# Second attention block: its row maxima start beside product 10 of the projection instead of product 8

## The chip, the cores and the metric

The kernel runs on one core of a Trainium2 chip. The metric is the device time of one execution in microseconds (us); the kernel before takes 1562.39 us, the median of three runs (1559.79 to 1567.15).

## The reference, cut to what matters

The program is two transformer layers in fp32 on 1024 rows of 512 features. The change touches the attention of the second layer: one sequence of 1024 rows, 32 heads of 16 features:

```python
qkv = x @ attn_qkvw + attn_qkvb
qkv = qkv.reshape(B, S, 3, HEADS, hd)                # HEADS = 32, hd = 16, S = 1024
scores = jnp.einsum('bhqd,bhkd->bhqk', q, k) * scale
probs = jax.nn.softmax(scores, axis=-1)              # needs the maximum of each row of scores
ctx = jnp.einsum('bhqk,bhkd->bhqd', probs, v)
return ctx @ attn_ow + attn_ob
```

Before it stand the first layer (another attention and a feed-forward block), behind it the output projection, a quantized linear layer and the norms.

## The kernel before, in words

Every fp32 matrix product with a long sum is made of three matmuls of a "high" and a "low" part, so one **product** of the query/key/value projection (128 x 512 outputs, 512 features, line 1450) is 12 matmuls of 512 columns in four steps of three. There are 24 products: 16 for queries and keys, then 8 for values. Products 0 and 1 are interleaved with the norm before; the main loop of TensorE runs products 2 to 23. Four PSUM banks take the products in turn, so product n needs the bank that ScalarE has emptied of product n - 4.

ScalarE takes a query/key product out of PSUM (`take_upper`, lines 1462 and 1466), GpSimd makes its low part (line 1479), and SyncE stores both parts to a scratch array in HBM (line 1493). From there they are read back as **stacks** (line 1796): for each group of four heads 16 features of query or key, high and low, stand under each other on 48 partitions, twice (from partitions 0 and 64). SyncE's queue is an order written by hand: stores of products 0 to 3, half of the stacks of group 0 (ScalarE's queue issues the other half), a wait until these have landed, stores of products 4 to 15 with the stacks of group 1 between them, and then the stacks of group 2 and all that follows.

The softmax needs row maxima before it can exponentiate. The kernel has 8 groups of heads with 64 **maxima** each, 512 in all: a maximum is one matmul of scores (48 rows, 512 columns, line 1931) into one of three ring banks, and one reduction of it on VectorE (line 2025), after which the bank is free. Every 32 maxima VectorE joins the halves (line 2034) and transposes them (line 2040), and SyncE writes them as a 49th row under the query stack. So the second computation of the scores (line 1948) already has the maximum taken off.

The first maxima stand between the matmuls of the products: two after step 0, two after steps 1 and 2, two after step 3. The rest stand in the 128 **units** of the second loop. A unit is four score matmuls (line 1948), two exponentials on ScalarE (line 1995) and four mixing matmuls, eight rows in the trace, for the unit before (line 1963). Where the maxima stand is set by three small functions: `maxima_beside` for the products, `maxima_at` and `maxima_before` for the units. The maxima that are left after the products are spread evenly over units 0 to 115; the last of them stands at the start of unit 116, and the units behind it have none. Within a unit with four maxima one stands first, two stand between the pairs of score matmuls, and one stands ahead of the mixing; a unit with three lacks the last of these.

The very first maximum waits for the stacks of group 0 to have landed (`stacks_in`), and every maximum from the fourth on waits until VectorE has taken the one three places before it.

Of the kernel before, what the change touches and what calls it, by code (L numbers as in the profile page):

```python
# [1727 lines left out]
def mha_heads(nc, io, scratch, later, shares, products, place, finish):  # L1728

    with ExitStack() as ctx:  # L1730
# [6 lines left out]
        HALF_MAX = 4 * NT  # L1737
        NMAX = NHALF * HALF_MAX
        TOTAL = NMAX * GROUPS
        FROM = 8  # L1740
        FIRST = 6 * (products.COUNT - FROM)
        AHEAD, INVERTED = 4, 6
        STACK_DMAS = 12
# [41 lines left out]
        def maxima_beside(n, part):  # L1785

            return max(6 * (n - FROM) + 2 * (part + 1), 0)

# [281 lines left out]
def two_layers(nc, io, out_dram):  # L2070
    with ExitStack() as ctx:
# [10 lines left out]
        with ExitStack() as first:  # L2082
# [20 lines left out]
            with ExitStack() as layer:  # L2103
# [59 lines left out]
                def finish(ctx, banks, started):  # L2163

                    return mha_tail(nc, ctx, ident, x, later, shares, out_dram, at, banks, started)

                mha_heads(nc, io, scratch, later, shares, products, place, finish)


# [60 lines left out]
```

How the kernel before makes its waits and increments, by code:

```python
def wait(engine, semaphore, value):  # L60
    if isinstance(value, int) and value <= 0:
        return
    engine.wait_ge(semaphore, value)
# [57 lines left out]
        @block.tensor  # L122
        def _(pe):
            def transposes(t):
                pe.wait_ge(h_ready, t + 1)
                wait(pe, ht_used, t - 1)
                for k in range(ND):
                    last = nc.tensor.transpose(pt[t % 2][:, k, :], hn[:, t % 2, k * P:(k + 1) * P], ident[:])
                last.then_inc(ht_ready, 1)
            for t in range(NT):
                if project is not None:
                    wait(pe, y_used, t - 1)
                    project(pe, t, py[t % 2]).then_inc(y_ready, 1)
                if hT is not None and t:
                    transposes(t - 1)
            if following is not None:
                pe.wait_ge(ht_used, NT // 2)
                for n in range(2):
                    following.product(pe, n, range(ND))
            if hT is not None:
                transposes(NT - 1)
# [1 line left out]
        @block.scalar  # L144
# [2 lines left out]
            if scalar_work is not None:  # L147
                scalar_work(act, 0)
                scalar_work(act, 1)
            for t in range(NT):
                while n < min(norms * (t + 1) + ahead, norms * NT):
                    act.wait_ge(var_ready, n + 1)
                    nc.scalar.activation(std[:, n % 2:n % 2 + 1], mv[:, n % 2, 1:2], ACT.Sqrt,
                                         bias=eps[:, 0:1]).then_inc(std_ready, 1)
```

## Time and profile before

| | us |
|---|---|
| median of three runs | 1562.39 |
| the profiled execution | 1565.31 |
| its span | 1563.5 |
| VectorE's maxima (L2025), 512 of 682 ns | 322.9 |
| TensorE's weight load for a maximum waited for VectorE (L1931), 254 times | 151.6 |
| TensorE waited for the stacks of group 0 | 4.9 |

The first layer and the norms take the time up to about 1073 us, products 0 to 23 that up to about 1180 us, the units that up to about 1494 us, and the output projection with what follows the rest. A matmul's duration in the rows includes its way through the array; consecutive matmuls overlap, so a stretch is read by the starts of its first and its next instruction. The weight loads (PEld) overlap with matmuls.

### The profile page before, as it was taken

The page shows a single profiled execution, that of the slowest core. Times are in us where ns is not written, and L with a number is a line of the kernel's source. Part 1 is how long each engine was busy: PE and PEld are TensorE (multiplying, and loading weights), DVE is VectorE, ACT ScalarE, POOL GpSimd, SP SyncE. Part 2 cuts the span into 40 slices and gives each one's busy share as a digit, 9 for nine tenths or more (in the row PEclk, how much of TensorE's full clock was granted, in tenths as well). Part 3 has the DMA queues.
Part 4 walks back from the last instruction along what each step waited for, and adds up shares of the span by engine and source line. Part 5 has one row for each costly group of instructions (what it writes and reads, how often), then busy time and mean ns, then how long its engine had stood idle before and what let it go on. Part 6 is the DMA issues. An engine that isn't in the chain of part 4 may idle for free. (4 is left out here: it accounts for less than half of the span.)

```text
span 1563.5 us, 22437 instructions
## 1 busy us (share of the span) xinstructions
PE 1468.4 (94%) x8030; PEld 969.9 (62%) x8030; DVE 1009.9 (65%) x1965; ACT 821.3 (53%) x1487; POOL 292.1 (19%) x276
## 2 busy tenths in 40 slices
PE   6866999999999999999979999899899999999998
PEld 4654677776766777776867888787554333333355
DVE  5753666666666666764654343364588999999546
ACT  4324666666666666653212222222316888888854
POOL 1772111111111211100000000001420243433131
PEclk9986999999999999999989999999999999999999
DMA  4143122221221211115412111104840444430001
GB/s 142 55 163 110 45 72 95 71 72 65 68 69 65 72 65 65 48 35 197 156 61 81 61 61 41 54 1 149 189 82 5 69 83 82 83 64 22 16 12 54
DMA packets 65522, 117.23 MB, mean 75 GB/s; under 512 B 14670, under 2 KB 34766, under 8 KB 64126
## 3 DMA queue, kind: packets, MB, share of 16 engines
q1 hardware_dynamic: 65060, 114.90, 25.2%
q10 hardware_dynamic: 288, 0.79, 0.3%
q8 instruction: 65, 1.06, 0.3%
q14 instruction: 45, 0.37, 0.1%
q0 software_dynamic: 64, 0.11, 0.0%
HBM read 82.78 MB, written 29.66 MB: 72 GB/s over the span
## 5 line engine op out<-in xcount | busy, mean ns | idle before, releaser
L2025 DVE TENSOR_REDUCE ah_minus_half<-ah_ring 128x1 f32<-128x512 f32 x512 | 322.9, 682 | 55.2 <-PE ah_ring L1931 51.7
L995 DVE CUSTOM_DVE_ANT_0 mh_score<-mh_score,mh_mask 128x128 f32<-128x128 f32 (+7 forms) x256 | 195.9, 765 | 181.0 <-PE mh_score L806 181.0
L1995 ACT ACTIVATE ah_probs<-ah_score 128x1024 f32<-128x1024 f32 x256 | 247.8, 1024 | 54.6 <-PE ah_score L1948 54.1
L916 ACT ACTIVATE mh_probs<-mh_score,mh_minus_max 128x128 f32<-128x128 f32 (+7 forms) x256 | 189.8, 742 | 39.9 <-DVE mh_minus_max L995 35.9
L1931 PE MATMUL ah_ring<-ah_k_stack,ah_q_stack 48*128 48x512 f32 x512 | 172.2, 454 | 10.1 <-DMA ah_k_stack<-qk_scratch 4.9
L1931 PEld LDWEIGHTS ah_ring<-ah_k_stack,ah_q_stack 48*128 48x128 f32 x512 | 77.9, 185 | 163.7 <-DVE ah_minus_half L2025 151.6
L1070 POOL TENSOR_TENSOR h_lo<-mh_pe,h_hi 64x512 fp32r<-64x512 f32 x64 | 81.8, 1279 | 458.9 <-ACT h_hi L902 455.3
L804 PE MATMUL mh_score<-shared,h_hi 128*128 128x512 f32 (+3 forms) x384 | 152.0, 396 | 3.0 <-ACT mh_probs L916 2.9
L1948 PE MATMUL ah_score<-ah_q_stack,ah_k_stack 49*128 49x512 f32 x512 | 151.3, 438 | 1.7 <-ACT ah_probs L1995 1.3
L1963 PE MATMUL ah_mix<-ah_probs,ah_v 128*32 128x512 f32 x1024 | 137.2, 608 | 0.6 <-ACT ah_probs L1995 0.6
L806 PE MATMUL mh_score<-shared,h_lo 128*128 128x512 f32 (+3 forms) x384 | 133.0, 346 | 0.0
L805 PE MATMUL mh_score<-shared,h_hi 128*128 128x512 f32 (+3 forms) x384 | 131.9, 343 | 0.0
L815 PE MATMUL mh_turn<-ident,mh_probs 128*128 128x128 f32 x672 | 107.7, 277 | 6.5 <-DVE mh_high_turned L1004 6.2
L804 PEld LDWEIGHTS mh_score<-shared,h_hi 128*128 128x128 f32 x384 | 73.1, 190 | 60.4 <-ACT mh_probs L916 36.8
L926 ACT COPY mh_high_turned<-mh_turn 128x128 f32<-128x128 f32 (+3 forms) x128 | 54.7, 427 | 98.3 <-PE mh_turn L820 98.3
L841 PE MATMUL mh_mix<-mh_high_turned,ck 128*64 128x512 f32 (+3 forms) x512 | 102.8, 524 | 0.0
L815 PEld LDWEIGHTS mh_turn<-ident,mh_probs 128*128 128x128 f32 x672 | 75.9, 141 | 27.4 <-issue 23.0
L1004 DVE COPY mh_high_turned<-mh_turn 128x512 f32<-128x512 f32 x128 | 88.0, 688 | 3.1 <-PE mh_turn L815 1.6
L1356 DVE TENSOR_TENSOR d<-x,ff_up 128x512 f32<-128x512 f32 x28 | 19.3, 689 | 101.3 <-PE ff_up L1309 101.3
L820 PE MATMUL mh_turn<-ident,mh_probs 128*128 128x128 f32 x480 | 84.0, 273 | 0.0
L1948 PEld LDWEIGHTS ah_score<-ah_q_stack,ah_k_stack 49*128 49x128 f32 x512 | 71.8, 185 | 19.6 <-ACT ah_probs L1995 13.5
L1330 ACT ACTIVATE x<-ff_gate 128x512 f32<-128x512 f32 x28 | 16.8, 599 | 126.8 <-PE ff_gate L1309 126.8
(238 smaller groups left out, 2869.5 us busy)
## 6 DMA issues: line engine op xcount, KB each, us to landing
mh_w<-in_w_pairs SPq DMA_DIRECT2D x16, 896.0 KB, 5.5
x<-in_w_inner SPq DMA_DIRECT2D x14, 768.0 KB, 4.1
pe_scratch<-fr_pe_out SPq DMA_DIRECT2D x4, 2048.0 KB, 6.6
mh_pe<-pe_scratch SPq DMA_DIRECT2D x16, 512.0 KB, 4.0
mh_spread<-inverse_scratch SPq DMA_DIRECT2D x64, 128.0 KB, 2.9
a_scratch<-mh_mixed SPq DMA_DIRECT2D x32, 256.0 KB, 2.4
x<-a_scratch SPq DMA_DIRECT2D x8, 1024.0 KB, 6.2
qk_scratch<-ai_ring SPq DMA_DIRECT2D x32, 256.0 KB, 2.8
```

Of the source, the lines that this page charges most:

```text
L804: nc.tensor.matmul(out, q_hi[:, i % 2, e, q], m["kt_hi"][e][:, k], start=True, stop=False)
L805: nc.tensor.matmul(out, q_hi[:, i % 2, e, q], m["kt_lo"][e][:, k], start=False, stop=False)
L806: last = nc.tensor.matmul(out, q_lo[:, i % 2, e, q], m["kt_hi"][e][:, k], start=False, stop=True)
L815: last = nc.tensor.transpose(turn_ps[0][:, j, :], probs[:, s % 2, j * P:(j + 1) * P], ident[:])
L841: last = nc.tensor.matmul(mix_ps[e * CR:(e + 1) * CR, q0:BANK], m["ck"][:, j, 0:CR], high_turned[:, j, e, q0:BANK], start=j == 0, stop=j = ...
L916: nc.scalar.activation(probs[:, s % 2, 0:width], score_ps[s % 2][:, base:base + width], ACT.Exp, bias=minus_max[:, s % 4:s % 4 + 1], scale ...
L995: nc.vector.tensor_tensor_reduce(out=scores, in0=scores, in1=mask[:, S - width:S], scale=-1.0, scalar=3e38, op0=ALU.add, op1=ALU.min, accu ...
L1931: return nc.tensor.matmul(ring[:, m % 3, :], q_stack[a][stack_rows(p, PARTS), c, t * P:(t + 1) * P], k_stack[a][stack_rows(p, PARTS), c, h ...
L1948: last = nc.tensor.matmul(score_ps[c][:, p, :], k_stack[a][rows, c, j * P:(j + 1) * P], q_stack[a][rows, c, half * BANK:(half + 1) * BANK] ...
L1963: last = nc.tensor.matmul(mix_ps[rows, :], v[j][:, 4 * g * 2 * HD + 32 * head:4 * g * 2 * HD + 32 * head + 32], probs[:, 2 * (u % 2) + c, ...
L1995: nc.scalar.activation(probs[:, 2 * (u % 2) + c, :], score_ps[c][:].rearrange("p e n -> p (e n)"), ACT.Exp, scale=MHA_SCALE).then_inc(prob ...
L2025: nc.vector.reduce_max(minus_half[:, m:m + 1], ring[:, m % 3, :], AX.X, negate=True).then_inc(max_taken, 1)
```

## The change

One constant is changed: maxima begin at product 10 instead of product 8.

```diff
@@ mha_heads @@
         TOTAL = NMAX * GROUPS
-        FROM = 8
+        FROM = 10
         FIRST = 6 * (products.COUNT - FROM)
         AHEAD, INVERTED = 4, 6
```

`FIRST`, the number of maxima beside products, goes from 6 x 16 = 96 to 6 x 14 = 84, and the units carry 428 instead of 416. `maxima_at` spreads these over the same 116 units: before 68 units have four maxima and 48 have three, now 80 have four and 36 have three.

On TensorE, at products 8 and 9 (the names `ai_w_hi_10965` and `10964` are the high weights of queries and keys, `ah_ring` is the ring of maxima), the kernel before has, from the last step of product 8 to the first of product 9:

```order
L1931 MATMUL ah_ring<-ah_k_stack_11696,ah_q_stack_11693 128x512 x2
L1450 MATMUL ah_score<-h_hi,ai_w_hi_10965 128x512
L1450 MATMUL ah_score<-h_lo,ai_w_hi_10965 128x512
L1450 MATMUL ah_score<-h_hi,ai_w_lo_10968 128x512
L1931 MATMUL ah_ring<-ah_k_stack_11696,ah_q_stack_11693 128x512 x2
L1450 MATMUL ah_score<-h_hi,ai_w_hi_10964 128x512
L1450 MATMUL ah_score<-h_lo,ai_w_hi_10964 128x512
L1450 MATMUL ah_score<-h_hi,ai_w_lo_10967 128x512
L1931 MATMUL ah_ring<-ah_k_stack_11696,ah_q_stack_11693 128x512 x2
```

The changed kernel has there only the matmuls of the products:

```order
L1450 MATMUL ah_score<-h_hi,ai_w_hi_10965 128x512
L1450 MATMUL ah_score<-h_lo,ai_w_hi_10965 128x512
L1450 MATMUL ah_score<-h_hi,ai_w_lo_10968 128x512
L1450 MATMUL ah_score<-h_hi,ai_w_hi_10964 128x512
L1450 MATMUL ah_score<-h_lo,ai_w_hi_10964 128x512
L1450 MATMUL ah_score<-h_hi,ai_w_lo_10967 128x512
```

Six pairs of maxima are gone from these two products; the first pair now stands behind step 0 of product 10. In the third unit of the second loop (`ah_v_11700` holds the values that the mixing there reads) a piece of the difference is:

```order
 L1931 MATMUL ah_ring<-ah_k_stack_11697,ah_q_stack_11694 128x512 x2
 L1948 MATMUL ah_score<-ah_q_stack_11693,ah_k_stack_11696 128x512 x2
+L1931 MATMUL ah_ring<-ah_k_stack_11697,ah_q_stack_11694 128x512
 L1963 MATMUL ah_mix<-ah_probs,ah_v_11700 32x512 x4
 L1931 MATMUL ah_ring<-ah_k_stack_11697,ah_q_stack_11694 128x512
```

A unit that had three maxima has a fourth ahead of its mixing; there are 12 more such units than before. ScalarE, GpSimd and SyncE issue the same instructions in the same order, and VectorE only joins, transposes and inverts beside other maxima.

## Rows read from the trace of the kernel before

**Rows 1.** The page's part 1: busy time, share of the span, instructions of each engine.
```profile
PE 1468.4 (94%) x8030; PEld 969.9 (62%) x8030; DVE 1009.9 (65%) x1965; ACT 821.3 (53%) x1487; POOL 292.1 (19%) x276
```

**Rows 2.** Stretches: length, busy us and count of each engine, granted clock, DMA share, GB/s.
```profile
1097.68:1103.39 5.71, 0.84 (x4) 0.38 (x2) 0.00 (x0) 1.55 (x3) 5.04 (x4) 0.91 0.73 99
1103.39:1109.68 6.29, 6.29 (x15) 3.41 (x16) 2.58 (x4) 0.32 (x1) 0.00 (x0) 0.54 0.92 240
1109.68:1114.37 4.69, 4.69 (x21) 2.58 (x19) 3.81 (x6) 1.78 (x4) 2.58 (x2) 1.00 1.00 183
1114.37:1180.34 65.97, 65.72 (x254) 36.08 (x252) 54.62 (x90) 14.79 (x26) 17.67 (x21) 1.00 0.47 108
1184.60:1188.14 3.54, 3.54 (x16) 1.31 (x15) 2.03 (x4) 1.19 (x2) 0.00 (x0) 0.57 0.02 5
1188.14:1467.70 279.56, 274.42 (x1770) 104.66 (x1769) 256.97 (x444) 227.27 (x242) 89.38 (x80) 1.00 0.31 58
```

**Rows 3.** TensorE in order of time: start, length, line, tiles [idle before, releaser].
```profile
1081.26 0.47 PE L1450 MATMUL ah_score<-h_hi,ai_w_hi 128*128 128x512 f32 x1 [1.67 <-PEq L87]
...
1097.68 0.39 PE L1450 MATMUL ah_score<-h_hi,ai_w_hi 128*128 128x512 f32 x1
...
1098.14 0.39 PE L1450 MATMUL ah_score<-h_hi,ai_w_lo 128*128 128x512 f32 x1
1103.39 0.80 PE L1931 MATMUL ah_ring<-ah_k_stack,ah_q_stack 48*128 48x512 f32 x2 [4.87 <-DMA ah_k_stack<-qk_scratch]
...
1114.37 0.50 PE L1450 MATMUL ah_score<-h_hi,ai_w_hi 128*128 128x512 f32 x1
...
1119.05 0.50 PE L1450 MATMUL ah_score<-h_hi,ai_w_hi 128*128 128x512 f32 x1
```

**Rows 4.** SyncE's queue in order of time, same columns.
```profile
1103.37 1.80 SPq L1493 DMA_DIRECT2D qk_scratch<-ai_ring  x4
...
1113.42 15.71 SPq L1493 DMA_DIRECT2D qk_scratch<-ai_ring  x9
```

**Rows 5.** ScalarE's takes of products 7 to 11 in order of time.
```profile
1098.51 0.73 ACT L1466 ACTIVATE ai_full<-ah_score,ai_bias 128x512 f32<-128x512 f32 x1
1109.36 0.69 ACT L1462 ACTIVATE ai_ring<-ah_score,ai_bias 128x512 fp32r<-128x512 f32 x1 [10.13 <-PE ah_score L1450]
1109.95 0.68 ACT L1466 ACTIVATE ai_full<-ah_score,ai_bias 128x512 f32<-128x512 f32 x1
...
1114.05 0.69 ACT L1462 ACTIVATE ai_ring<-ah_score,ai_bias 128x512 fp32r<-128x512 f32 x1 [2.91 <-PE ah_score L1450]
...
1118.72 0.69 ACT L1462 ACTIVATE ai_ring<-ah_score,ai_bias 128x512 fp32r<-128x512 f32 x1 [2.90 <-PE ah_score L1450]
...
1123.43 0.69 ACT L1462 ACTIVATE ai_ring<-ah_score,ai_bias 128x512 fp32r<-128x512 f32 x1 [2.93 <-PE ah_score L1450]
```

**Rows 6.** The chain that ended last: start, length, what; mixing of successive units.
```profile
1188.21 1.00 PE ah_mix L1963 x8
1190.92 0.99 PE ah_mix L1963 x8
1193.05 0.99 PE ah_mix L1963 x8
...
1466.78 0.99 PE ah_mix L1963 x8
```

**Rows 7.** VectorE in order of time in two units.
```profile
1189.67 2.48 DVE L2025 TENSOR_REDUCE ah_minus_half<-ah_ring 128x1 f32<-128x512 f32 x4 [0.49 <-PE ah_ring L1931]
1192.38 1.89 DVE L2025 TENSOR_REDUCE ah_minus_half<-ah_ring 128x1 f32<-128x512 f32 x3 [0.22 <-PE ah_ring L1931]
1194.51 2.48 DVE L2025 TENSOR_REDUCE ah_minus_half<-ah_ring 128x1 f32<-128x512 f32 x4 [0.24 <-PE ah_ring L1931]
```

**Rows 8.** The page's part 5: groups, xcount | busy us, mean ns | idle before, releaser.
```profile
L2025 DVE TENSOR_REDUCE ah_minus_half<-ah_ring 128x1 f32<-128x512 f32 x512 | 322.9, 682 | 55.2 <-PE ah_ring L1931 51.7
...
L1931 PE MATMUL ah_ring<-ah_k_stack,ah_q_stack 48*128 48x512 f32 x512 | 172.2, 454 | 10.1 <-DMA ah_k_stack<-qk_scratch 4.9
```

## The prediction

> **What bounds the kernel now.** I read the page's busy shares first, then TensorE, ScalarE, SyncE and VectorE in order of time where the maxima begin, then the stretches with their granted clock, and last the chain of waits through the units.
>
> No engine is full over the whole span: VectorE's share is 65%, TensorE's weight loads take 62% [rows 1]. So each stretch has to be read for itself.
>
> Where the maxima begin, TensorE runs products 2 to 7 without a gap: 72 matmuls from 1081.26 to 1097.68, 16.42 / 72 = 0.228 us each, 2.74 us for a product of twelve [rows 3]. It then runs three matmuls of product 8 and stands until 1103.39, because the first maximum needs the stacks of group 0 [rows 3]. When it goes on, the granted clock of the rest of product 8 is 0.54, near the lower of its two levels, 1.2 GHz; from 1109.68 on it is 1.00 again, 2.4 GHz [rows 2]. From there a product with six maxima takes 4.68 us (1114.37 to 1119.05) [rows 3].
>
> In the units VectorE sets the pace. Four reductions take 2.48 us and three take 1.89, and between two units VectorE is idle for 0.22 to 0.24 us until TensorE has put out the next maximum [rows 7]. A unit with four maxima lasts 2.71 us and one with three 2.13 [rows 6]; that is the reductions and this gap. Counted over the chain: between the mixing at 1188.21 and that at 1466.78 lie 113 units, 66 with four maxima and 47 with three by the spreading function. 66 x 2.70 + 47 x 2.12 = 277.8, and the rows have 278.6 [rows 6]. So one more maximum in a unit costs 0.58 us, and joins, transposes and inverses cost 0.8 us in all.
>
> **The change part by part.** *Products 8 and 9 lose their twelve maxima, and the wait moves.* Before, the two products last from 1097.68 to 1114.37, 16.69 us [rows 3]. Without maxima they are 24 matmuls of 0.228 us, 5.47 us, if nothing else holds them. That is 11.22 us less. The sum splits into 5.0 us of standing (1098.37, the end of the third matmul's slot, to 1103.39), 2.3 us of low clock (6.29 us for the rest of product 8 [rows 2], against 4.69 less 0.68 for its first three matmuls at full clock), and 3.9 us for the maxima (twice 4.69 less 2.74).
>
> Is the wait gone or only moved? Product 10 would begin at 1097.68 + 5.47 = 1103.15, and its first step ends at 1103.83. There the first maximum asks for the stacks. SyncE's queue waits for the same landing and goes on at 1103.37 [rows 4]; so the stacks are there 0.46 us early. The cover is thin, but each microsecond of a later landing costs only that microsecond, and the old order would lose it too.
>
> Is anything else late then? Products 8 to 11 need the banks of products 4 to 7, and the last of these was emptied by 1099.24 (1098.51 + 0.73) [rows 5]; product 11 begins after 1107. Product 12 needs ScalarE to have taken product 8, and that take needs the store of product 4, which SyncE issues only after the stacks, at 1103.37 [rows 4]. When it lands no row shows directly; but before, ScalarE took product 8 at 1109.36 as soon as TensorE had finished it [rows 5], so it had landed by then. Even with that late bound the two takes end at 1110.63, and product 12 begins at 1103.15 + 2 x 4.68 = 1112.5. Products 13, 14 and 15 begin 4.68 us apart from there (1117.2, 1121.9, 1126.6), and the takes that they need began before at 1114.05, 1118.72 and 1123.43 [rows 5], again each over a microsecond earlier than needed with its 1.27 us added. The stores of products 8 on stand in SyncE's queue from 1113.42 [rows 4], as before, and no product asks for them at once. So the bounds of this step are -11.2 us, with up to 0.3 us more because the ring is empty at product 10, and -3.9 us if the standing and its clock were not there to be saved. I take -11.2, what the rows add up to.
>
> *Twelve maxima more in the units.* Twelve units go from three maxima to four: 12 x 0.58 = +7.0 us. The bounds are 0, if TensorE's other work covered them, and 12 x (0.682 + 0.454) = +13.6 us, if a whole reduction (0.682 us) and a matmul at its mean (0.454 us) [rows 8] stood one behind the other. I take 0.58, because 113 units bear it out.
>
> The joins, transposes and rows of maxima come about three units later at the start of the loop and in the same unit at its end (the last maximum is in unit 116 both times). Units 0 and 8 read rows whose maxima all stand beside products; later groups have more room than that. These I cost at nothing.
>
> A rule speaks against this sum. The Trainium skill, "Perfetto Trace Analysis", section "Identifying the Most-Contended Engine", takes the engine of highest occupancy for the limit and does not accept matmul busy time for TensorE. By it VectorE with its 512 reductions would be the limit, the first reduction would come 0.4 us later, and the time would be 1562.8. In the product stretch the trace does not agree: there VectorE is busy for 54.62 of 65.97 us [rows 2], so a maximum beside a product costs more than its reduction, and moving it pays.
>
> *Sum:* -11.2 + 7.0 = -4.2 us. Against the profiled execution's own 1565.31 us that is 1561.1. That execution was 2.9 us above the median of the runs; against the median, 1562.39, it is **1558.2 us**, 0.27% less. A change within 0.5%, about 7.8 us, is what a measurement of this kernel can't tell from none.
>
> **The rivals.**
> 1. *The standing was not worth saving.* If the stacks land just in time for the old order in most executions, only the 3.9 us of maxima are saved: -3.9 + 7.0 = +3.1, 1565.5. For it: the three runs spread over 7.4 us, and one profile shows one landing. Against: the wait in it is no rounding, 4.87 us, and it sits behind a store and a load chain that each execution runs.
> 2. *The maxima are hidden in the units.* Then nothing is paid back: -11.2, 1551.2, and -11.5 with the empty ring. For it: TensorE's own work leaves idle time in each unit with four maxima. Against: the count over 113 units, which leaves 0.8 us unexplained, not 7.
> 3. *TensorE's clock falls in the units.* Units with four maxima make TensorE stand for VectorE ahead of the mixing. The one unit at a low clock, the third, lasts 3.54 us at 0.57 with three maxima [rows 2], 1.42 more than its like. From three such units on the gain is eaten, and from nine on the kernel is more than 0.5% slower; a quarter of the 80 units with four maxima would be +28.4 - 4.2 = +24.2, 1586.6. Against: the granted clock is 1.00 over the 279.56 us with 66 such units [rows 2]. The Trainium skill, "TensorE: Matmul & The Clock Gate", section "A second HAM failure mode: psum-queue depth-cycling", says that short idling while matmuls cycle through PSUM banks can make the clock go back and forth; this trace does not show it in the units.
> 4. *The maxima cost both engines in series.* With the upper bound: -11.2 + 13.6 = +2.4, 1564.8. The same count speaks against it.
>
> That the change doesn't do what it says can be left out: the order of instructions shows the pairs moved.
>
> **How the numbers follow.** Forecast 76%, rival 1 8%, rival 2 7%, rival 3 4%, rival 4 5%. Rivals 1 and 4 end within 0.5%, as does the forecast but for its edge: with some 3 us for the scatter of a median of runs, 4 of its 76 points lie beyond 7.8 us faster and 1 beyond 7.8 us slower. So faster 7 + 4 = 11%, slower 4 + 1 = 5%, the rest 84%. The range is 1553 to 1564.5: the forecast with that scatter, toward rival 4 above and toward rival 2 below.
>
> **What would show it.** Right: the first row of line 1931 stands at about 1103.8 with no or almost no wait for the stacks; no stretch of granted clock near 0.5 behind it; the first unit begins at about 1169, 11 us earlier; the stretch from the third unit's mixing to the last maximum is about 6 to 7 us longer, with unit lengths still 2.70 and 2.12. Step 1 is wrong if TensorE stands anywhere between products 8 and 16, above all for ScalarE's take of product 8 or 9. Step 2 is wrong if units with four maxima in a row get longer than 2.70, or if the granted clock of the units is below 1.00. The forecast as a whole is wrong if the units take back more than the products give.

## The result and the profile after

The changed kernel takes 1557.41 us, the median of 20 runs (1554.33 to 1560.65), against 1563.59 us for 20 runs of the kernel before on the same chip (1558.08 to 1567.75). The ratio is 0.9959, 95% interval 0.995 to 0.9968: by it 6.4 us less, between 5.0 and 7.8; the medians differ by 6.2 and the means by 5.3. The forecast was 4.2 us less. One run of one experiment, 1674.6 us at a mean granted clock of 0.83, is left out of its figures below. The profiled execution took 1556.03 us (its span 1554.2), that of before 1565.31.

TensorE of the changed kernel in order of time, where the maxima begin:

```profile
1094.74 0.39 PE L1450 MATMUL ah_score<-h_hi,ai_w_hi 128*128 128x512 f32 x1
...
1100.18 0.39 PE L1450 MATMUL ah_score<-h_hi,ai_w_hi 128*128 128x512 f32 x1
...
1100.95 0.50 PE L1931 MATMUL ah_ring<-ah_k_stack,ah_q_stack 48*128 48x512 f32 x2
...
1104.73 0.50 PE L1450 MATMUL ah_score<-h_hi,ai_w_hi 128*128 128x512 f32 x1
```

The rows are the first matmuls of products 8 and 10, the first pair of maxima, and the first matmul of product 11. The pair carries no bracket: the 4.87 us wait of [rows 3] is gone, not moved. SyncE's queue, which waits for the same landing, went on 0.65 us before the pair:

```profile
1100.30 1.81 SPq L1493 DMA_DIRECT2D qk_scratch<-ai_ring  x4
```

The stretches, with the columns of [rows 2]: products 8 and 9, products 10 to 23, from the first score of the units to the second unit's mixing, from there to the third unit's mixing (the third unit, whose low clock before the prediction prices), and from there to the last maximum:

```profile
1094.74:1100.18 5.44, 5.44 (x25) 4.50 (x24) 0.00 (x0) 1.67 (x3) 5.14 (x4) 1.00 0.71 99
1100.18:1166.02 65.84, 65.59 (x253) 35.96 (x252) 53.24 (x87) 16.80 (x29) 20.27 (x24) 1.00 0.61 145
1166.02:1169.96 3.94, 3.72 (x15) 1.80 (x15) 3.94 (x7) 3.93 (x4) 0.00 (x0) 1.00 0.00 0
1169.96:1172.66 2.70, 2.61 (x18) 1.01 (x17) 2.49 (x5) 2.03 (x4) 0.00 (x0) 1.00 0.00 0
1172.66:1458.30 285.64, 279.69 (x1781) 106.59 (x1780) 263.83 (x458) 226.29 (x242) 89.43 (x80) 1.00 0.30 57
```

Set against [rows 2 and 3], and against the same cuts in the trace of before, the profiled pair differs so (us):

| stretch | before | after | difference | forecast |
|---|---|---|---|---|
| start of the span to product 8 | 1097.68 | 1094.74 | -2.94 | none |
| products 8 and 9 | 16.69 | 5.44 | -11.25 | -11.2 |
| product 10 to the first unit | 65.97 | 65.84 | -0.13 | 0 to -0.3 |
| first two units, to the third unit's mixing | 7.80 | 6.64 | -1.16 | +0.6 |
| third unit's mixing to the last maximum | 279.56 | 285.64 | +6.08 | +6.4 |
| last maximum to the end | 95.80 | 95.90 | +0.10 | 0 |

The two forecasts for the units are the +7.0 of the sum, split 1 to 11 over its twelve maxima. The first line has no part in the change: its work is the same in both, and over three profiles of each kernel it lies at 1094.1 to 1097.7 before and 1094.7 to 1097.3 after. From product 8 on the pair differs by -6.36.

The chain of waits of the changed kernel has the same unit lengths as [rows 6]:

```profile
1172.73 0.99 PE ah_mix L1963 x8
1174.86 0.99 PE ah_mix L1963 x8
1177.57 0.99 PE ah_mix L1963 x8
...
1457.38 0.99 PE ah_mix L1963 x8
```

2.13 us for three maxima and 2.71 for four. And the two groups of [rows 8], from part 5 of the page after:

```profile
L2025 DVE TENSOR_REDUCE ah_minus_half<-ah_ring 128x1 f32<-128x512 f32 x512 | 321.9, 681 | 49.5 <-PE ah_ring L1931 46.0
...
L1931 PE MATMUL ah_ring<-ah_k_stack,ah_q_stack 48*128 48x512 f32 x512 | 173.7, 451 | 6.1
```

Count and busy time are the same to within 1%; what went is the idle ahead of them.

### The profile page after: what moved, and what is told of

It is laid out like the page before. It is cut to its first block and busy times, and to the rows that moved or that the text cites. A ratio compares the mean times of both kernels' runs of the same rounds, so it can differ in the third digit from the quotient of the medians.

```text
span 1554.2 us, 22437 instructions
## 1 busy us (share of the span) xinstructions
PE 1464.2 (94%) x8030; PEld 967.8 (62%) x8030; DVE 1009.1 (65%) x1965; ACT 820.6 (53%) x1487; POOL 292.2 (19%) x276
## 3 DMA queue, kind: packets, MB, share of 16 engines
q8 instruction: 65, 1.06, 0.3%
```

## The experiments

All ratios are against the kernel before on the same chip. Two theories stand against each other. The first is that of the prediction: the standing behind the wait and the low clock after it (7.3 us) are what the change saves beside the maxima themselves, and the units take about 0.58 us back per maximum. The second: what counts is only where the maxima stand, and the wait costs nothing.

**The early start kept, with the changed kernel's number of maxima in the units.** Maxima begin at product 8, but the last two products have none. So the units carry 428 as in the changed kernel, while the wait stays.

```diff
-        FIRST = 6 * (products.COUNT - FROM)
+        FIRST = 6 * (products.COUNT - FROM - 2)
...
-            return max(6 * (n - FROM) + 2 * (part + 1), 0)
+            return min(max(6 * (n - FROM) + 2 * (part + 1), 0), FIRST)
```

> 84 maxima beside products as in the changed kernel, but they begin at product 8 as before and the last two products, 22 and 23, have none. So the units carry 428, and TensorE still meets the stacks at product 8. My theory (the wait at product 8 and the low clock behind it are what was saved): wait of about 4.9 us and granted clock near 0.54 behind it are still there, products 22 and 23 give 3.9 us back, the units cost 6 to 7 us more: 2 to 3 us slower than before, ratio 1.001 to 1.002. Rival (the gain is that maxima went from products to units, whichever products): as the changed kernel, 0.996.

Measured: 1567.4 us, the median of eleven runs, ratio 1.0026 (1.0014 to 1.0038). Slower, as the first theory has it, and a little more than its 1.001 to 1.002; 0.996, the number of the second, is far outside. The profile is from a further execution.

> The kernel with the last two products free of maxima and the start at product 8, for a profile at the usual clock. My theory: wait at product 8 near 4.9 us with low clock behind it, product 8 and 9 together 16.7 us, products 22 and 23 together 5.5 us, the stretch of units with maxima 6 us longer than before. Rival (moving maxima is what pays): no wait or the products before 22 shorter than before.

It took 1572.32 us. TensorE at the first maximum, then stretches: three matmuls of product 8 and the wait, the rest of product 8, the last two products with the step to the units, the low-clock units at their start, and the rest of the units:

```profile
1104.17 0.80 PE L1931 MATMUL ah_ring<-ah_k_stack,ah_q_stack 48*128 48x512 f32 x2 [5.25 <-DMA ah_k_stack<-qk_scratch]
```

```profile
1098.08:1104.17 6.09, 0.84 (x5) 0.38 (x3) 0.00 (x0) 1.55 (x3) 5.04 (x4) 0.80 0.73 93
1104.17:1109.81 5.64, 5.64 (x15) 3.09 (x15) 2.52 (x4) 0.31 (x1) 0.00 (x0) 0.61 0.91 254
1170.78:1177.23 6.45, 5.78 (x26) 4.43 (x24) 1.35 (x3) 1.47 (x4) 0.00 (x0) 1.00 0.00 0
1181.64:1197.70 16.06, 16.06 (x65) 6.17 (x64) 8.96 (x17) 7.28 (x8) 0.00 (x0) 0.51 0.01 2
1197.70:1475.99 278.29, 272.48 (x1734) 103.89 (x1733) 256.99 (x445) 220.65 (x236) 89.25 (x80) 1.00 0.32 58
```

The wait and the low clock behind it are both there. In the trace of before the last two products with the step to the units are:

```profile
1170.64:1180.34 9.70, 9.45 (x38) 5.16 (x36) 8.02 (x14) 1.48 (x4) 0.00 (x0) 1.00 0.00 0
```

Twelve maxima taken from them save 3.25 us (6.45 against 9.70), where 3.9 was reckoned. This kernel and the changed one issue the same 512 reductions, and differ by 0.67% in ratio. The Trainium skill, "Perfetto Trace Analysis", section "Identifying the Most-Contended Engine", takes the engine of highest occupancy for the most contended one. Read as what sets the time of the whole span, that would make these two nearly equal, and the measurement does not agree.

**A seventh maximum beside each product.** From the changed kernel: 98 instead of 84 beside products, 14 fewer in units.

```diff
-        FIRST = 6 * (products.COUNT - FROM)
+        FIRST = 7 * (products.COUNT - FROM)
...
-            return max(6 * (n - FROM) + 2 * (part + 1), 0)
+            return max(7 * (n - FROM) + (2, 5, 7)[part], 0)
```

> Maxima begin at product 10 as in the changed kernel, but seven stand beside each product (two, three, two): 98 beside products, 414 in the units. My theory (a maximum costs 0.58 us in a unit, and VectorE has 0.74 us free in the middle part of a product): units 14 x 0.58 = 8.1 us shorter than in the changed kernel, products 14 x 0.2 to 0.4 = 2.8 to 5.6 us longer; ratio to before 0.9925 to 0.9945. Rival (VectorE sets the pace beside products as well, so a seventh maximum costs a whole reduction, 0.68 us, there): products 9.5 us longer, ratio about 0.997.

Measured: 1559.41 us, 0.9967 (0.9955 to 0.9979), no gain over the changed kernel. VectorE in two products of this kernel, in order of time:

```profile
1104.18 4.48 DVE L2025 TENSOR_REDUCE ah_minus_half<-ah_ring 128x1 f32<-128x512 f32 x7 [0.73 <-PE ah_ring L1931]
...
1109.39 4.50 DVE L2025 TENSOR_REDUCE ah_minus_half<-ah_ring 128x1 f32<-128x512 f32 x7 [0.72 <-PE ah_ring L1931]
```

A product lasts 5.21 us instead of 4.68, so the seventh costs 0.53, more than the theory's 0.2 to 0.4 and less than the rival's 0.68: it costs about what a maximum costs in a unit (0.55, below). The theory missed; the rival's ratio of 0.997 came out, though its price was too high. The interval overlaps that of the changed kernel, so six or seven is all one.

**Is the low clock at the start of the units the join's doing?** In the trace of before, the third unit runs at 0.57 [rows 2]; the changed kernel's first profile has no such unit. Here the kernel before joins its third 32 maxima ten maxima later, out of the first unit.

```diff
-                    if m - 2 >= HALF_MAX * (joined + 1):
+                    if m - (12 if joined == 2 else 2) >= HALF_MAX * (joined + 1):
```

> The kernel before with one thing moved: VectorE joins and transposes the third set of 32 maxima ten maxima later, so in the fourth unit and not in the first. Theory (the join in the first unit holds the ring, TensorE stands longer there, and the clock falls to 0.57 for the third unit): that stretch is gone, 1.2 to 1.7 us faster, ratio 0.999. Rival (the fall of the clock there is chance, or is set by the exponential's table load alone): the low clock stays, ratio 1.000.

Measured: 1563.91 us, 0.9996 (0.9987 to 1.0005). The chain of waits has two units at 3.87 and 3.57 us at the start, so the low clock came without the join in that place, and the join is not needed for it:

```profile
1184.77 1.86 PE ah_mix L1963 x8
1188.64 1.86 PE ah_mix L1963 x8
1192.21 0.99 PE ah_mix L1963 x8
```

**Does a still later start pay?** One constant each: 9, 11 and 14 in place of 8.

```diff
-        FROM = 8
+        FROM = 9
```

> Maxima begin at product 9: 90 beside products, 422 in the units. TensorE reaches the first maximum 3.4 us after product 8 begins, where the profiles so far show the stacks landing 2.6 to 5.8 us after it. My theory (the standing is what was saved, and it shortens by the 2.7 us of each product put before it): a wait of 0 to 2.4 us without a low clock, products 8 and 9 together 7.4 to 9.8 us, units 3.1 us longer than in the kernel before: ratio 0.9965 to 0.999, between the two kernels. Rival (the count of maxima beside products alone matters): half of the changed kernel's gain, 0.998, with a wait as long as before.

Measured: 1558.62 us, 0.9979 (0.9959 to 0.9999). TensorE's first maximum and the stretches before and behind it:

```profile
1102.16 0.50 PE L1931 MATMUL ah_ring<-ah_k_stack,ah_q_stack 48*128 48x512 f32 x2 [1.68 <-DMA ah_k_stack<-qk_scratch]
```

```profile
1096.92:1102.16 5.24, 3.56 (x17) 2.63 (x15) 0.00 (x0) 1.55 (x3) 5.00 (x4) 1.00 0.71 100
1102.16:1105.92 3.76, 3.76 (x15) 2.09 (x15) 2.50 (x4) 0.98 (x2) 0.07 (x1) 1.00 0.80 276
```

Product 8 fills part of the standing; 1.68 us are left, and the clock stays at 1.00. Products 8 and 9 take 9.00 us, and from product 8 to the end this profile has 457.4 us, less than any of the changed kernel (459.5 to 460.8). The timed runs have it the other way round, with intervals that overlap, so starts at 9 and at 10 are not told apart.

```diff
-        FROM = 8
+        FROM = 11
```

> Maxima begin at product 11: 78 beside products, 434 in the units. My theory (nothing is left to wait for at product 10, and six maxima are 1.95 us beside a product against 3.1 us in the units): 1.1 us slower than the changed kernel, ratio 0.9965. Rival (a later start goes on paying): 0.994 or less. Second rival (ScalarE's takes, which wait for the stores, hold TensorE as in the kernel that begins at product 14): a wait at product 12 or 13, 1 us or more slower still.

Measured: 1560.23 us, 0.9987 (0.9972 to 1.0002), 0.28% over the changed kernel's ratio, more than was expected. Its stretches for products 10 to 21, the one unit at a low clock, and the units from there to the last maximum:

```profile
1099.86:1154.03 54.17, 54.17 (x212) 30.50 (x210) 41.26 (x66) 15.11 (x26) 20.07 (x22) 1.00 0.74 176
...
1167.78:1171.64 3.86, 3.86 (x17) 1.51 (x16) 2.36 (x5) 1.71 (x3) 0.00 (x0) 0.60 0.00 0
1171.64:1461.00 289.36, 283.05 (x1788) 107.64 (x1788) 267.52 (x464) 227.08 (x242) 89.30 (x80) 1.00 0.30 56
```

Product 10 without maxima saves 1.97 us (54.17 against 56.14 after); the units from the first score on take 297.28 us, 3.7 to 5.0 more than in three profiles of the changed kernel (292.28 to 293.61). No product waits for ScalarE's takes, as the second rival had it: the 54.17 us are 2.72 for product 10, 4.55 for product 11 and 4.69 for each of ten more. With no wait left to save, the exchange loses.

```diff
-        FROM = 8
+        FROM = 14
```

> Maxima begin at product 14: 60 beside products, 452 in the units. My theory (a maximum costs 0.325 us net beside a product, 0.58 in a unit): against the changed kernel four products are 1.95 us shorter (-7.8) and the units 24 x 0.58 = 13.9 us longer: 6.1 us slower than the changed kernel, ratio to before 0.9995 to 1.001. Rival 1 (maxima in the units cost reduction and matmul in series, 1.14 us): 24 x 1.14 - 7.8 = 19.5 us slower than the changed kernel, ratio 1.0085. Rival 2 (the units hide them): 7.8 us faster than the changed kernel, 0.991.

Measured: 1576.3 us, 1.0082 (1.0069 to 1.0095). The theory's number, near 1, failed; the rival's 1.0085 came out, but not by its mechanism. Three things add up. TensorE stands 3.29 us at product 14, because ScalarE's take of product 10 waited 6.06 us for a store (TensorE's row names no releaser, but it starts 0.10 us after the end of the two takes, at 1116.01):

```profile
1116.11 0.47 PE L1450 MATMUL ah_score<-h_hi,ai_w_hi 128*128 128x512 f32 x1 [3.29 <-issue]
```

```profile
1114.74 0.69 ACT L1462 ACTIVATE ai_ring<-ah_score,ai_bias 128x512 fp32r<-128x512 f32 x1 [6.06 <-DMA qk_scratch<-ai_ring]
```

Three units at the start run at a low clock (4.16, 4.16 and 3.92 us at 0.50 to 0.54). And at the end of the units a write of row maxima stands in SyncE's queue ahead of a load of sums, for which VectorE's reciprocal then waits (SyncE, VectorE, and two stretches):

```profile
1434.37 4.31 SPq L1817 DMA_DIRECT2D ah_q_stack<-ah_rows  x8
1438.79 0.59 SPq L1521 DMA_DIRECT2D as_sums<-ah_out  x1
```

```profile
1440.69 0.25 DVE L1534 RECIPROCAL as_inverse<-as_sums 128x16 f32<-128x16 f32 x1 [1.75 <-DMA as_sums<-ah_out]
...
1446.74 2.48 DVE L2025 TENSOR_REDUCE ah_minus_half<-ah_ring 128x1 f32<-128x512 f32 x4 [1.67 <-PE ah_ring L1931]
```

```profile
1431.00:1441.00 10.00, 9.30 (x57) 3.19 (x57) 7.79 (x16) 7.14 (x8) 0.17 (x1) 1.00 0.03 7
1441.00:1456.00 15.00, 14.44 (x55) 5.89 (x55) 9.98 (x17) 7.03 (x8) 4.71 (x4) 0.55 0.11 25
```

VectorE stood 1.75 us and TensorE, waiting for it, 1.06; then TensorE's clock fell to 0.55 for the next 15 us. The ratio lies 1.23%, 19 us, above the changed kernel's, 13 more than the theory's 6.1. An estimate from the rows accounts for that: 3.3 for the stall, 4.1 for the three units above 2.70 each, and 6.5 for the four units from the mixing at 1439.41 to that at 1456.17 (16.76 us instead of 10.2). In the changed kernel the same reciprocal starts without a wait, some 2 us behind its load's issue at the second such place (1422.35 and 1424.51): the margin there is thin.

**The first exponential's table load.** From the changed kernel: an exponential on one column ahead of ScalarE's copy of the fifth of the eight value products, so that ScalarE loads its table before the units.

```diff
+        early = sb("early", [P, 1])
...
+                if t == 4:
+                    nc.scalar.activation(early[:], products.bias[:, 0:1], ACT.Exp, scale=MHA_SCALE)
```

> The changed kernel with one more instruction: ScalarE takes a 128 x 1 exponential (its result is not used) ahead of its fifth copy of the values, so the 1.28 us load of the exponential's table no longer stands in the first unit. My theory: the first exponential begins 1.3 us earlier and TensorE stands less in the first unit: 1.0 to 1.3 us faster than the changed kernel, more where the clock would have fallen there; ratio to before 0.994 to 0.9955. Rival (the first unit waits for VectorE's ring as much as for the exponential): no faster than the changed kernel, 0.996.

Measured: 1557.21 us, 0.9951 (0.993 to 0.9971). That lies in the theory's range, but the interval holds the rival's 0.996 as well, so the time does not decide, and the kernel is not to be told from the changed one. ScalarE in order of time (lines are one higher here):

```profile
1149.29 1.28 ACT L2010 ACT_TABLE_LOAD   x1
...
1168.62 2.98 ACT L1996 ACTIVATE ah_probs<-ah_score 128x1024 f32<-128x1024 f32 x3 [0.59 <-PE ah_score L1949]
```

The load is out of the way and the first exponential starts 0.54 us after the first score instead of 1.26, but the first mixing still comes 3.94 us after it. In this profile, ScalarE's table load was not what the first mixing waits for.

**Both kernels, unchanged, twice more.** One profile each cannot tell what belongs to a kernel and what to an execution.

> The kernel before, unchanged, for a second profile. Question: is the low clock of the third unit a part of the kernel or of one execution? If a part: granted clock near 0.57 again in the third unit, and its mixing begins 7.9 us after the first score of the first unit. If chance: another number of slow units, from none to three.

> The changed kernel, unchanged, for a second profile. If the change removes the low clock at the start of the units: granted clock 1.00 there again, third mixing 6.7 us after the first score. If chance: one to three slow units, 8 to 11 us. The wait for the stacks at product 10 is under 0.5 us and products 8 and 9 take 5.4 to 5.5 us in either case.

> The kernel before, for a third profile: wait at product 8 between 1.8 and 5.3 us, one to four slow units at the start if that is chance; stretch of units less 1.35 to 1.6 us for each slow one is 286 us.

> The changed kernel, for a third profile: products 8 and 9 take 5.44 us, no wait over 0.5 us at product 10; none to two slow units at the start; stretch of units less 1.35 to 1.6 us for each slow one is 292.3 us.

They took 1559.45, 1559.88, 1563.69 and 1558.82 us. Stretches of the changed kernel's second profile: to the second unit's mixing, the third unit, and on to the last maximum:

```profile
1168.54:1172.49 3.95, 3.73 (x16) 1.80 (x16) 3.95 (x7) 3.94 (x4) 0.00 (x0) 1.00 0.00 0
1172.49:1176.36 3.87, 3.87 (x17) 1.54 (x16) 2.52 (x6) 1.87 (x3) 0.00 (x0) 0.56 0.00 0
1176.36:1462.00 285.64, 279.65 (x1781) 106.65 (x1780) 263.83 (x458) 226.27 (x242) 89.19 (x80) 1.00 0.30 57
```

The last row is the 285.64 us of the first profile again; the third unit took 3.87 us instead of 2.70, at clock 0.56. The kernel before in its second profile, first TensorE at the first maximum, then stretches at that place and at the start of the units:

```profile
1096.71 0.50 PE L1931 MATMUL ah_ring<-ah_k_stack,ah_q_stack 48*128 48x512 f32 x2 [1.76 <-DMA ah_k_stack<-qk_scratch]
```

```profile
1094.11:1096.71 2.60, 0.84 (x4) 0.38 (x2) 0.00 (x0) 1.77 (x4) 2.44 (x3) 1.00 0.44 96
1096.71:1100.50 3.79, 3.79 (x15) 2.09 (x15) 2.51 (x4) 0.32 (x1) 2.75 (x3) 1.00 0.80 276
...
1175.59:1191.43 15.84, 15.84 (x63) 5.97 (x62) 8.53 (x15) 7.50 (x8) 0.00 (x0) 0.51 0.00 2
```

Here the stacks came 3.1 us earlier relative to product 8, the wait was 1.76 us, and the clock did not fall: products 8 and 9 took 11.08 us, not 16.69. In the same execution four units at the start ran at 0.51. The third profile of the kernel before has the long wait again:

```profile
1103.28 0.79 PE L1931 MATMUL ah_ring<-ah_k_stack,ah_q_stack 48*128 48x512 f32 x2 [5.05 <-DMA ah_k_stack<-qk_scratch]
```

The three profiles of each kernel side by side, from product 8 on (us):

| | before | after |
|---|---|---|
| products 8 and 9 | 16.69, 11.08, 16.34 | 5.44, 5.44, 5.44 |
| first score to last maximum | 287.36, 292.19, 288.76 | 292.28, 293.61, 293.51 |
| of it, units at a low clock | 1, 4, 2 | 0, 1, 1 |
| last maximum to the end | 95.80, 94.35, 93.35 | 95.90, 95.85, 95.96 |
| product 8 to the end | 465.82, 463.59, 464.42 | 459.46, 460.74, 460.75 |

On the mean of three the change is 464.6 to 460.3, -4.3 us. It is made of -9.3 at products 8 and 9, -0.1 up to the units, +3.7 in the units and +1.4 behind the last maximum.

## Why the prediction was right, point by point

*What bounds the kernel.* Right. Each stretch had its own limit, and the place where the same maxima stand moved the time by 0.67% between the kernel with its last two products free and the changed one. One reading of the prediction is wrong: that a maximum beside a product costs more than its reduction, so that moving it pays. Its own sum has 3.9 us for twelve, 0.33 each, less than the 0.58 of a unit; moving a maximum alone loses, as the start at 11 shows, and only the wait makes the move pay.

*Products 8 and 9, -11.2.* Right for the execution it was read from: 5.44 us were left, 5.47 forecast. For the mean over executions it was too large, because the standing is not a constant: 4.87, 1.76 and 5.05 us in three profiles, and the low clock follows only the long ones. The mean of three is -9.3. So rival 1 was partly true, in one execution of three. How rare that is, SyncE's queue tells in the other kernels, since the loads of these stacks are issued ahead of product 8 in all of them: in twelve of thirteen profiles it went on 4.8 to 6.2 us after product 8 began, and only in this one 2.6. The 1.68 us left with the start at 9 is no second case: there the stacks came 5.2 us after product 8 began, and the start is later.

*Whether the wait is only moved.* Right. By SyncE's queue the stacks were there 0.65 us ahead of the first pair, and 0.36 and 0.27 in the two other profiles of the changed kernel (0.46 forecast). In none of the three does the pair wait; the cover is as thin as forecast, and it held. In the kernel with the early table load it was down to 0.02.

*Nothing else late.* Right in the result. The takes of ScalarE do wait for stores now, which no row of before could show:

```profile
1103.11 0.69 ACT L1462 ACTIVATE ai_ring<-ah_score,ai_bias 128x512 fp32r<-128x512 f32 x1 [6.71 <-DMA qk_scratch<-ai_ring]
...
1112.80 0.69 ACT L1462 ACTIVATE ai_ring<-ah_score,ai_bias 128x512 fp32r<-128x512 f32 x1 [5.96 <-DMA qk_scratch<-ai_ring]
```

But product 8's two takes are over at 1104.38 (1103.70, the start of the second, and its 0.68), and product 12, which needs them, begins at 1109.42. In the kernel that starts at product 14 products follow each other in 2.74 us, and the same wait becomes a 3.29 us stall.

*Twelve maxima more in the units, +7.0.* This is the term that was mis-sized: +4.92 in the profiled pair. Three parts make up the 2.1. From the third unit's mixing on, 11 maxima cost 6.08, 0.55 each and not 0.58, 0.3 in all. The stretch to the second unit's mixing lasts 3.94 instead of 4.26, another 0.3; it no longer holds the third join, and the kernel with seven beside each product, which has the join there, shows 4.37 at full clock. That makes the join a candidate, no more, since the kernel with the late join has 4.37 as well, at 0.88. And before, the third unit ran at 0.57, 1.42 above its like, which the prediction saw and left standing on both sides; in the changed kernel's profile no unit did. Over three profiles each the term is +3.7, because the kernel before had one, four and two such units (1.2 to 1.7 us each by comparing executions) and the changed one none, one and one.

*Rival 2* (maxima hidden) and *rival 4* (in series) fall with 0.55 per maximum. *Rival 3* did not come about: the clock is 1.00 over 285.6 to 285.7 us of units, in three profiles alike. The kernel that starts at 14 shows that the fear was not idle: where VectorE stood 1.75 us for something else, TensorE's clock fell for 15 us.

*Luck in the number.* The sum of -4.2 is the profiles' mean of -4.3 because errors cancel: the products gave 1.9 less than the sum had, the units took 3.3 less, and 1.4 came behind the last maximum, where nothing was forecast. And 1558.2 is within 0.8 us of the measured 1557.41 partly because the median of the kernel before was 1562.39 in three runs and 1563.59 in twenty.

*What stays open.* The profiles give -4.3 on the mean, the timed runs -6.4 (-5.0 to -7.8). With three profiles of each kernel that scatter by 2.2 and 1.3 us from product 8 on, the 2 us between them cannot be assigned. The early landing, one profile in three here and one in thirteen over all kernels, may be part of it: weighed as one in thirteen, the products would give -10.7 and the sum -5.7 (an estimate from these rows).

Why the units of the changed kernel start with fewer slow ones is not shown either: the join is not needed for a slow unit, and the table load moved ahead left one slow unit as well. But the start may have a hand in it. Over thirteen profiles, the kernels that start at 8 have 1, 4, 2, 2 and 4 such units, those that start at 9, 10 or 11 have 0, 0, 1, 1, 1, 1 and 1, and the one that starts at 14 has 3. The prediction left one such unit standing on both sides.

Nor is the +1.4 behind the last maximum explained. Most of it, 1.0 on the mean, is the clock in the first product of the quantized linear layer, twelve matmuls of line 1602. The chain of waits has them so in the changed kernel's first profile and in the second of the kernel before:

```profile
1502.45 4.54 PE ah_score L1602 x12
```

```profile
1507.44 2.98 PE ah_score L1602 x12
```

The granted clock of that stretch is 0.66 in all three profiles of the changed kernel and in the first of before, and 1.00 in the two others of before.

## What to carry to other kernels

Work that is put early to fill an engine's gaps can start earlier than its data: look at the first instruction that waits for a load, and move the start to where the load has landed, but no further, since past that point the work only changes places (here starts at 9, 10, 11 and 14 gave 0.9979, 0.9959, 0.9987 and 1.0082, the first two not told apart). Price a stall with what follows it: of 7.3 us here 2.3 were low clock behind the standing. And before a microsecond or two of one profile goes into a sum, take the same kernel's profile again; what one profile shows may be that execution's and not the kernel's.

## What the runs showed of the hardware that was not expected

- The wait for one load at one place was 1.76 us in one execution and 4.87 and 5.05 in two others of the same kernel. After 1.76 (and 1.68 with the start at product 9, and 3.29 with the start at 14) the granted clock of TensorE stayed at 1.00; after 4.87 and 5.25 it was 0.54 and 0.61 for the next 6 us.
- At the start of the units, none to four of them ran at a granted clock of 0.51 to 0.60 from one execution to the next, 1.2 to 1.7 us each; the number varies within one kernel (1, 4 and 2 before), and whether the kernel has a part in it is open.
- A 1.75 us stand of VectorE in the units, in which TensorE stood 1.06 us, was followed by 15 us of TensorE at 0.55. In the same execution TensorE stood 3.29 us at product 14 and went on at 1.00, so the length of one stand does not tell whether the clock falls.
